# Reordering ScalarE's queue in the scan stage: decays first, then the projections' evictions, then the transform's

## The diff under test

Only the places in ScalarE's queue change. Within unit s both decays (s + 0.3 and s + 0.6) now stand first, then the projections' evictions (from s + 0.62 on, in their old order), then the transform's (s + 0.75 to s + 0.95). Before, a projection's eviction stood at its fraction plus 0.15, which for most is between the two decays, and a transform part that ends inside a unit was evicted at that point. The places of `finish` (2.05 and 3.05) stay, and so do all other queues and every instruction.

```diff
                 def turn(i, has_last, has_next):
-                    steps_ = [(JOB_AT[j] + 0.15, "job", j) for j in range(JOBS)]
-                    steps_ += [(ends[j] - 0.1 + (0.1 if j > 1 else 0), "fft", j) for j in range(FJOBS)]
+                    steps_ = [(int(JOB_AT[j]) + 0.62 + JOB_AT[j] % 1 / 20, "job", j) for j in range(JOBS)]
+                    steps_ += [(np.ceil(ends[j]) - 0.05 - (np.ceil(ends[j]) - ends[j]) / 5, "fft", j) for j in range(FJOBS)]
                     steps_ += [(e // 2 - 0.7 if e % 2 == 0 else e // 2 - 0.4, "decays", e) for e in range(2, 34)]
                     steps_ += [(at, "finish", k) for k, at in enumerate(END_ACT)]
                     for _, what, j in sorted(steps_):
```

## The computation

```python
def _mamba_branch(xz, conv_w, conv_b, xproj_w, dtproj_w, dt_bias, A_log, Dp):
    x, z = jnp.split(xz, 2, axis=1)
    x = jax.nn.silu(_causal_dwconv(x, conv_w, conv_b))
    x_dbl = jnp.einsum('bdl,ed->bel', x, xproj_w)
    dt, Bm, Cm = (x_dbl[:, :r], x_dbl[:, r:r + n], x_dbl[:, r + n:])
    delta = jax.nn.softplus(jnp.einsum('brl,dr->bdl', dt, dtproj_w) + dt_bias[None, :, None])
    dA = jnp.exp(jnp.einsum('bdl,dn->lbdn', delta, -jnp.exp(A_log)))     # the decays
    dBu = jnp.einsum('bdl,bnl,bdl->lbdn', delta, Bm, x)
    def step(h, ab):
        h = ab[0] * h + ab[1]
        return (h, h)
    _, hs = lax.scan(step, jnp.zeros_like(dA[0]), (dA, dBu))
    y = jnp.einsum('lbdn,bnl->bdl', hs, Cm) + Dp[None, :, None] * x
    return y * jax.nn.silu(z)
...
xf = jnp.fft.fftn(x, axes=(-2, -1))                                      # the transform
xc = jax.nn.silu(conv(concat(xf.real, xf.imag)) + fft_conv_b)
x_out = jnp.fft.ifftn(lax.complex(re, im), axes=(-2, -1))
v = jnp.abs(x_out * jnp.max(silu(z), axis=-1, keepdims=True))
y = out + out_b[:, :, ::-1] + layernorm(v)
return jnp.einsum('bdl,od->blo', y, out_proj_w)
```

## The kernel as it stood

| | |
|---|---|
| median of 3 runs | 2766.57 us (2764.6 to 2767.02) |
| the profiled execution's own time | 2762.53 us |
| its span | 2760.7 us |
| busy over the span | PE 79%, DVE 71%, ACT 44%, POOL 32% |
| from 270 to 1700 us, which holds the scan stage (1430 us) | PE 1238.04 us busy, DVE 1120.52, ACT 795.32, POOL 806.20; granted TensorE clock 0.94 of full |

### One profiled run, no edit

How to read it: one execution, slowest core, us unless ns; L and a number is a source line. 1 busy time by engine, 2 the same in 40 slices (tenths; PEclk the granted TensorE clock), 3 DMA queues, 4 the chain that set the end, 5 groups by cost and what they waited for, 6 DMA issues and landing times. The chain is left out here.

```text
span 2760.7 us, 28088 instructions
## 1 busy us (share of the span) xinstructions
PE 2186.7 (79%) x9417; PEld 1352.8 (49%) x9417; DVE 1954.2 (71%) x2098; ACT 1225.2 (44%) x2049; POOL 882.6 (32%) x549
## 2 busy tenths in 40 slices
PE   3604879798897988979798882169989999899987
PEld 2303624343343433334343331158778887788876
DVE  6710158878889788888979894767668676686765
ACT  1002456555565655656655551433433334333332
POOL 0063036656565565666666571000000000000000
PEclk7856989899999999999999996579989999899998
DMA  7012233333232332333332224400000000000000
GB/s 260 0 26 76 89 131 116 116 99 121 102 137 102 107 127 88 136 115 109 127 112 106 103 105 101 124 12 12 19 1 19 0 19 8 11 19 0 15 12 5
DMA packets 110232, 206.21 MB, mean 75 GB/s; under 512 B 10489, under 2 KB 87476, under 8 KB 93153
## 3 DMA queue, kind: packets, MB, share of 16 engines
q1 hardware_dynamic: 104288, 195.90, 20.4%
q0 software_dynamic: 5888, 9.61, 1.8%
HBM read 181.72 MB, written 27.26 MB: 76 GB/s over the span
## 5 line engine op out<-in xcount | busy, mean ns | idle before, releaser
L400 POOL TENSOR_TENSOR m_h<-m_h,m_crow 128x1024 f32<-128x1024 f32 x256 | 596.5, 2352 | 481.7 <-DVE m_h L707 298.9
L714 DVE TENSOR_TENSOR_SCAN m_h<-m_dA,m_h 128x1024 f32<-128x1024 f32 x256 | 577.0, 2279 | 193.6 <-ACT m_dA L498 188.7
L644 PE MATMUL m_psY<-m_h,mc_ident 128*128 128x512 f32 x768 | 367.1, 615 | 59.7 <-DVE m_h L720 55.3
L498 ACT ACTIVATE m_dA<-m_delta,m_negA 128x510 f32<-128x510 f32 x512 | 329.8, 679 | 169.9 <-DVE m_h L714 168.7
L707 DVE TENSOR_TENSOR m_h<-m_brow,m_dx 128x2048 f32<-128x2048 f32 x128 | 336.2, 2626 | 3.0 <-PE m_psY L644 2.6
L613 PE MATMUL m_psF<-m_G,mc_wf 128*128 128x512 f32 x640 | 297.8, 612 | 12.4 <-ACT m_Z L509 12.4
L644 PEld LDWEIGHTS m_psY<-m_h,mc_ident 128*128 128x128 f32 x768 | 148.2, 195 | 255.3 <-issue 176.6
L1453 PE MATMUL a_bank<-a_XT,a_M 128*128 128x128 f32 x1536 | 207.7, 289 | 46.9 <-DVE a_XT L1778 46.2
L1628 ACT ACTIVATE a_QT<-a_bank 128x256 f32<-128x256 f32 x192 | 74.6, 389 | 346.4 <-PE a_bank L1453 346.4
L1453 PEld LDWEIGHTS a_bank<-a_XT,a_M 128*128 128x128 f32 x1536 | 193.0, 201 | 66.4 <-DVE a_XT L1778 49.3
L613 PEld LDWEIGHTS m_psF<-m_G,mc_wf 128*128 128x128 f32 x640 | 121.3, 195 | 186.7 <-issue 161.0
(11 more groups left out here) (315 smaller groups left out, 3192.2 us busy)
## 6 DMA issues: line engine op xcount, KB each, us to landing
m_brow<-bc_scratch SPq DMA_DIRECT2D x64, 1024.0 KB, 4.7
m_crow<-bc_scratch SPq DMA_DIRECT2D x64, 1024.0 KB, 4.6
cr_convw<-in_convw SPq DMA_DIRECT2D x1, 5120.0 KB, 21.2
e_w<-in_w SPq DMA_DIRECT2D x16, 256.0 KB, 2.9
slots_scratch<-r_zeros SPq DMA_DIRECT2D x1, 2560.0 KB, 9.7
e_xs<-slots_scratch SPq DMA_DIRECT2D x8, 320.0 KB, 5.0
rows_scratch<-e_ys POOLq DMA_DIRECT2D x8, 320.0 KB, 4.7
xrows<-in_x SPq DMA_DIRECT2D x4, 512.0 KB, 5.4
```

The source lines that it names most:

```text
L400: pool.tensor_tensor(hs, hs, crow[:, g % 2, 2 * k:2 * k + 2, :], ALU.mult).then_inc(hc_done, 1)
L498: ins = act.activation(dA[:, e % 2, n, :, 1:], dr, ACT.Exp, scale=negA[:, r, k:k + 1])
L644: mm = pe.matmul(psY[:, c, :], lhsT=ident[:], rhs=turned(h[:, un % NB, n, :]), start=False, stop=un >= 14 and n == last - 1)
L714: dve.tensor_tensor_scan(hq, dA[:, k].rearrange("p n s l -> p (n s l)"), hq, 0.0, ALU.mult, ALU.add).then_inc(scan_done, 1)
```

## Forecast, written ahead of the run

The prediction took TensorE's own waits in the scan stage as the bound. Gains of 32 us (half sums) and 14 us (slow matmuls), less 9 us (transform's third eviction), made 37 us: 2729 us, range 2700 to 2755.

## On the chip

The kernel now needs 1.2% less time.

The changed kernel takes 2729.35 us (median of four runs, 2725.09 to 2741.3) against 2765.59 us before: ratio 0.9878, 95% interval 0.9851 to 0.9905, so 36 us faster. The prediction was 2729 us.

The account below looks back on a forecast made before the run.

Parts of the forecast that it names:

- Which engine the end hangs on: Scan stage: TensorE is idle little, so only what shortens its own waits reaches the end.
- The half sums: Units 8 to 15: VectorE ends a pass about 4.5 us sooner; over seven pass boundaries 32 us less waiting.
- my first theory: Softplus evictions alone: only VectorE's last waits of a pass reach the end, so nearly the whole gain, 2725 to 2740 us.
- The table loads: At the dt eviction one table load goes; it got no worth of its own, and no work was to be removed.
- The slow matmuls at the boundary: Four matmuls after the long wait took 3.78 against 1.98 us; about 2 us at each of seven boundaries, 14 us gained.
- the transform's third eviction: Unit 3: it now follows the whole softplus chain; 1.1 us more TensorE waiting in each of 8 passes, 9 us lost.
- dt: Unit 2: its eviction falls behind a second decay, but its scan comes earlier and a table load goes; put at zero.
- slack: First half of a pass: shorter scan waits gain nothing there, since TensorE is the later engine.
- the main term: Seven pass boundaries: VectorE about 4.5 us sooner at each, 32 us less TensorE waiting for half sums.
- the strongest way to the other side: Each of 16 dt evictions slips by 2.29 + 1.30 us; TensorE loses 57 us more, kernel about 2787 us.

## Afterwards

### Why the prediction was right in its time and wrong in parts

**The main cause.** The change is faster because in the second half of each pass ScalarE's decays (the factors that VectorE's scans read) no longer stand behind evictions of projections that wait for TensorE. A chain runs there from an eviction in the middle of the pass, which TensorE releases, over decays and scans to the half sums (VectorE's partial sums over the states), for which TensorE waits at the end of the pass. It took 72.3 us in each steady pass before (72.6 us in one) and 67.0 us after; of the 5.3 us, 4.1 us come from the order alone and 1.2 us from a table load that it drops. With only the evictions of units 7 to 12 moved it took the same 67.0 us, and the kernel took 2723.74 us against 2768.51 us before, so this part carries all of the gain, and more. Seven times 5.3 us would be 37 us; the rest is TensorE's busy time, which in the scan stage is 12.8 us lower in this kernel than in the whole change (1169.96 against 1182.76 us). TensorE stands less: its idle time in a steady pass fell from 18.06 to between 13.02 and 13.95 us, its wait for half sums in the whole stage from 55.3 to 29.9 us, and the stage from 1351.07 to 1325.11 us in the profiles.

**Which engine the end hangs on: right.** The prediction held that only what shortens TensorE's own waits counts, and that VectorE's 188.7 us of waits for decays are mostly not worth their length. They fell by only 29.6 us and the kernel still gained; in much of the rest ScalarE itself waits for TensorE (125.4 us for one line of the transform's evictions alone, 93.9 us before).

**The half sums, predicted as 32 us (4.5 us at each of seven pass boundaries): right in kind, a little too large.** The wait two units before the boundary (1.43 us) went entirely, that at the boundary went from 5.66 to 3.24 us: 3.85 us a pass, about 27 us at seven boundaries. The last pass, which was not in the sum, waits 1.4 us longer, so the whole stage gained 25.4 us. A wait for late evictions of the transform, 6.2 us in the stage, also went and was not in the sum.

**Which move does it: not said, and my first theory on it was wrong.** The last evictions of a pass (softplus, units 11 and 12) look decisive, since the last long scan wait stands behind them. With them moved alone the kernel took 2762.44 us, a gain of 0.16%: VectorE was still held at unit 9, and of the 5.17 us of waits that went it lost 3.4 us again to GpSimd's multiplications. The chain became 1.7 us shorter, and TensorE's busy time in most passes about as much longer. With everything else moved and only these two left in place it took 2770.19 us, no gain at all. With units 8 to 12 moved, where no table load goes, it took 2755.26 us and the chain 68.2 us. So the full gain came only with the chain freed from unit 7 to unit 12.

**The table loads: missed as a term.** The new order puts Silu evictions side by side and drops 23 table loads. The prediction held that the change removes no work; it named one load that goes and gave it no worth. With all put back the changed kernel took 2752.89 instead of 2741.87 us: 11 us of the 26 us gained on that chip. By the traces it is mostly the one in unit 7, on the way to the scan of unit 9: with the loads back that scan waits 9.49 instead of 8.20 us, and the boundary wait is 4.43 instead of 3.24 us; over the stage that is 7.2 us more of waiting for half sums. The chain becomes 1.2 us longer with the loads put back (67.0 to 68.2 us), and as much shorter when the eviction of unit 7, which drops this load, is moved beside those of units 8 to 12. They are not the whole cause: 23 loads of 1.28 us would be 29.5 us, and without the softplus moves the dropped loads bring nothing.

**The slow matmuls at the boundary, predicted as 14 us: not there.** This step failed. The prediction let the four matmuls behind the shorter wait run in 1.98 us. At six of the seven boundaries they still took 3.39 to 3.78 us (2.49 us at the first), against 3.78 us before. TensorE's busy time over the six steady passes was 880.3 us against 879.7 us, where 2 us less in each was forecast, and in the whole stage it rose by 3.0 us.

**The costs, predicted as 9 us for the transform's third eviction and nothing for dt: small as said, but in another place.** TensorE's wait for that eviction's line grew from 12.4 to 16.1 us, 3.7 us, and its wait for dt fell from 54.9 to 52.0 us. But the first half was called slack, and there the moves cost: the whole change took 2741.87 us, and 2723.74 us with units 0 to 6 and the transform's evictions left as they were. Of these 18 us, the traces show 5.3 us in the first pass (187.83 against 182.50 us from the stage's start to the first boundary), where the second decays wait for a scan that has not yet run and hold an eviction: TensorE stood 10.9 us for it instead of 8.6 us. Another 10.9 us lie in the six steady passes (961.22 against 950.30 us), where TensorE waits about as long in both kernels (80.9 against 79.8 us) but has more busy time, 880.3 against 870.5 us, at a granted clock of 0.95 to 0.97 against 0.95 to 0.98 in the passes. Why the clock falls more often there was not tried.

So 2729 us came out so closely by luck. The mechanism of the main term was right; but the slow matmuls were counted and not there, the half sums and the cost of the transform's eviction were taken too high, and the dropped loads and the loss in the first half were left out. Measured a second time the same change was worth 26 us and not 36 us; why stays open, since both traces of the changed kernel are of executions near 2742 us. Of the strongest way to the other side, dt evictions that slip by a scan and two decays, nothing happened: their wait fell by 2.9 us, and it was back at 54.9 us with the table loads put back.

### What to carry to other kernels

In an in-order queue, put the work that another engine's chain waits for ahead of the evictions that wait for a third engine, but only where that chain is the later one: here seven moved items gained 45 us, and moving the rest gave 18 us of it back, the larger part of that as TensorE's busy time. A chain with several waits gives its full gain only when it is freed as a whole: an engine that is freed at one place can be caught at the next. Measure such a chain from the event that starts it to the one that ends it: here its length repeated within 0.1 us in most kernels, while the time of a pass moved by several microseconds with TensorE's clock. When instructions change places, look at which table loads appear or vanish, and whether one of them lies on the chain.

### What the runs showed of the hardware

The clock can give back what a shorter wait gains. With only the softplus evictions moved, TensorE's idle time in a steady pass was 1.4 us less than before (16.65 against 18.06 us) and its busy time in most passes 1.4 us more (147.17 against 145.74 us), so these passes took 163.8 us in both kernels. In a run with only units 8 to 12 moved, passes with the same 14.5 us of waits took 157.82 us at a granted clock of 0.97 and 163.82 us at 0.94; their first part, up to the last eviction of the convolution, took 89.62 and 95.61 us with 9.38 us of waits in each. So a difference of one wait can show as nothing or as several microseconds, and a pass has to be compared by idle and busy time apart. Why the clock differs between passes with equal waits was not tried.

Two of VectorE's instructions on two SBUF tensors stood still, by their lengths, while GpSimd multiplied: 4.13 us instead of 2.28 us, and 3.62 us instead of 1.20 us, each ending about its usual length after GpSimd's end.

A table load took 1283 ns in every group of the trace. The Trainium skill, "ScalarE: Activation LUTs", section "What ACT_TABLE_LOAD costs", gives the same 1283 ns and adds about 1380 ns of drain; the rows show no such gap (L513 ends at 1100.63 us, the load starts at 1100.65 us, and the decays behind it start at 1101.95 us).
